# Expert weights loaded one round earlier, and a new order of the last rounds around the routing

### What is the reference?

```python
x = layernorm(x + attn(x))            # q softmax over 16, k softmax over tokens, state = k^T v
x = layernorm(x + xattn(x, ctx))      # softmax attention, 16 heads of 16
g = gelu(x @ wg1 + bg1); probs = softmax(g @ wg2)
top_vals, top_idx = top_k(probs, 2)
h = gelu(einsum('nd,edh->enh', x, w_in)); o = einsum('enh,ehd->end', h, w_out)
y = einsum('ne,end->nd', gates, o)    # gates: top_vals at top_idx, else 0
x = layernorm(x + y)
```

### What does the change do?

The half weights that were loaded, and split, as steps 2 to 17 are now steps 1 to 16; the order among the other steps of the rounds is kept, and the last `ewh` and `ewl` of the tail fall away for one in the first rounds. In the last rounds POOL takes the normalisation power `pw1:15` ahead of the first scatter, and the others stand at other places between the scatters. DVE makes the tables of the first tiles later, `low:0` ahead of group 2's choice, and `QM1:15` ahead of the tables. PE turns tile 0 ahead of `cnt:1`, does `lg:2` after it, and parts `up:0` in two halves with `cnt:2` and the turn of tile 1 between them.

```diff
--- before.py
+++ after.py
@@ -339,7 +339,7 @@
                 one(word, emit)
             for i in range(3, NB - 1):
                 for step, lag in steps:
-                    if 0 <= i - lag < NB + 2 * (step in ("weights", "ewh", "ewl")):
+                    if 0 <= i - lag < NB + (step in ("weights", "ewh", "ewl")):
                         emit(step, i - lag, (i - lag) % 2, (i - lag) // 2)
             for word in tail.split():
                 one(word, emit)
@@ -382,15 +382,16 @@
                     sp.wait_ge(s_xcT, b - 1)
                     sp.wait_ge(s_xb, b - 1)
                     load(half, p)
-                if step == "weights" and b >= 2:
-                    if b >= 4:
-                        sp.wait_ge(s_ewl, b - 3)
+                if step == "weights" and b >= 1:
+                    e, q = (b - 1) // 2, (b - 1) % 2
+                    if b >= 3:
+                        sp.wait_ge(s_ewl, b - 2)
                     else:
                         sp.wait_ge(s_wsp_l, KC * 3)
-                    sp.dma_start(EWF[p].rearrange("p (k n) -> p k n", k=(KC, HC)[p]), (w_in, w_out)[p][half - 1])\
-                      .then_inc(s_ewld[p], 16)
-            pipeline("load:2 weights:2",
-                     "load/0 weights/0", emit, "load:15 weights:15 weights:16 weights:17")
+                    sp.dma_start(EWF[q].rearrange("p (k n) -> p k n", k=(KC, HC)[q]), (w_in, w_out)[q][e])\
+                      .then_inc(s_ewld[q], 16)
+            pipeline("load:2 weights:1 weights:2",
+                     "load/0 weights/0", emit, "load:15 weights:15 weights:16")
 
             def tile_load(t):
                 if t >= NX:
@@ -562,8 +563,8 @@
                      "pw0/2 qn/1 n1/2 xb/0 x1b/2 n2/5 nr/4 qs/0", emit,
                      "pw0:13 qn:14 n1:13 xb:15 x1b:13 n2:10 nr:11 qs:15 "
                      "pw0:14 qn:15 n1:14 x1b:14 n2:11 nr:12 pw0:15 "
-                     "sc:0 sc:1 pw1:15 sc:2 sc:3 sc:4 sc:5 sc:6 sc:7 sc:8 pw2:12 sc:9 sc:10 sc:11 sc:12 sc:13 sc:14 pw2:13 "
-                     "sc:15 sc:16 x1b:15 sc:17 pw2:14 sc:18 sc:19 pw2:15 "
+                     "pw1:15 sc:0 sc:1 sc:2 sc:3 x1b:15 sc:4 sc:5 pw2:12 sc:6 sc:7 sc:8 sc:9 sc:10 sc:11 pw2:13 sc:12 sc:13 sc:14 sc:15 sc:16 "
+                     "pw2:14 sc:17 sc:18 sc:19 pw2:15 "
                      "sc:20 sc:21 sc:22 sc:23 sc:24 sc:25 sc:26 sc:27 sc:28 sc:29 sc:30 sc:31")
 
             def put(t):
@@ -736,10 +737,11 @@
                     if b >= EARLY:
                         act.wait_ge(s_l_ps, 1)
                     copy(GG[:, half % (EARLY // 2), :], bank[B_GH][:, 0:P], s_gcp)
-                if step == "ewh" and b >= 2:
-                    act.wait_ge(s_ewld[p], 8 * b - 8 * p)
-                    act.activation(EW_v[:, half - 1, 0, p, :], EWF[p], ACT.Copy, scale=WSCALE).then_inc(s_ewh, 1)
-            pipeline("XCTh:0 wh:1 XCTh:1 wh:2 qe:0 ke:0 gw:0 qkT:0 qe:1 ke:1 OT:0 K2:0 V2:0 XCTh:2 qkT:1 X1T:0 qe:2 ke:2 OT:1 QM0:0",
+                if step == "ewh" and b >= 1:
+                    e, q = (b - 1) // 2, (b - 1) % 2
+                    act.wait_ge(s_ewld[q], 16 * (e + 1))
+                    act.activation(EW_v[:, e, 0, q, :], EWF[q], ACT.Copy, scale=WSCALE).then_inc(s_ewh, 1)
+            pipeline("XCTh:0 wh:1 XCTh:1 wh:2 qe:0 ke:0 gw:0 qkT:0 qe:1 ke:1 OT:0 K2:0 V2:0 XCTh:2 qkT:1 X1T:0 qe:2 ke:2 OT:1 QM0:0 ewh:1",
                      "ex0/4 ex1/4 ex2/4 ex3/4 XCTh/0 qkT/1 X2T/6 K2/2 X1T/2 MTc/3 V2/2 lns/4 rec/4 ewh/1 "
                           "gcp/6 OT/1 qe/0 ke/0 QM0/2", emit,
                      "ex0:11 ex1:11 ex2:11 ex3:11 XCTh:15 qkT:14 X2T:9 K2:13 X1T:13 MTc:12 V2:13 lns:11 rec:11 ewh:14 gcp:9 OT:14 "
@@ -747,7 +749,7 @@
                      "ex0:12 ex1:12 ex2:12 ex3:12 exps:0 qkT:15 X2T:10 K2:14 X1T:14 MTc:13 V2:14 second:0 lns:12 rec:12 OT:15 "
                      "pcp:0 QM0:14 ewh:15 "
                      "ex0:13 ex1:13 ex2:13 ex3:13 K2:15 X2T:11 lns:13 rec:13 gcp:11 X1T:15 MTc:14 V2:15 ewh:16 QM0:15 "
-                     "ex0:14 ex1:14 ex2:14 ex3:14 MTc:15 lns:14 rec:14 ex0:15 X2T:12 ex1:15 ex2:15 ex3:15 ewh:17 "
+                     "ex0:14 ex1:14 ex2:14 ex3:14 MTc:15 lns:14 rec:14 ex0:15 X2T:12 ex1:15 ex2:15 ex3:15 "
                      "lns:15 rec:15 X2T:13 gcp:13 gelu:1 X2T:14 exps:1 X2T:15 second:1 gcp:15 gelu:2 high:0 "
                      "exps:2 second:2 high:1")
             act.preload_act_table(ACT.Gelu)
@@ -1139,9 +1141,10 @@
                     if past(b, 2):
                         dve.wait_ge(s_x2, b - 1)
                     dve.tensor_tensor(R2[p], bank[B_AO2][:, 0:D], XR[b % 4], ALU.add).then_inc(s_r2, 1)
-                if step == "ewl" and b >= 2:
-                    dve.wait_ge(s_ewh, b - 1)
-                    dve.scalar_tensor_tensor(EW_v[:, half - 1, 1, p, :], EWF[p], WSCALE, EW_v[:, half - 1, 0, p, :],
+                if step == "ewl" and b >= 1:
+                    e, q = (b - 1) // 2, (b - 1) % 2
+                    dve.wait_ge(s_ewh, b)
+                    dve.scalar_tensor_tensor(EW_v[:, e, 1, q, :], EWF[q], WSCALE, EW_v[:, e, 0, q, :],
                                              ALU.mult, ALU.subtract).then_inc(s_ewl, 1)
                 if step == "s2":
                     dve.wait_ge(s_r2, b + 1)
@@ -1182,10 +1185,10 @@
                      "qsum:15 s1:14 krec:15 "
                      "mx0:13 mx1:13 mx2:13 mx3:13 choice1:0 choice2:0 R2:11 s2:11 ewl:14 STm:15 O2T:12 gate1:0 s0:15 dest:0 gate2:0 "
                      "QM1:14 R1:15 s1:15 "
-                     "mx0:14 mx1:14 n1:15 mx2:14 mx3:14 R2:12 s2:12 full:0 O2T:13 nr:13 full:1 QM1:15 full:2 mx0:15 mx1:15 mx2:15 "
-                     "R2:13 n2:12 mx3:15 s2:13 ewl:15 O2T:14 nr:14 ewl:16 R2:14 n2:13 s2:14 ewl:17 O2T:15 nr:15 n2:14 R2:15 s2:15 "
-                     "choice1:1 n2:15 choice2:1 gate1:1 dest:1 gate2:1 "
-                     "choice1:2 low:0 choice2:2 whose:0 gate1:2 dest:2 gate2:2 low:1 whose:1")
+                     "mx0:14 n1:15 mx1:14 mx2:14 mx3:14 R2:12 s2:12 O2T:13 nr:13 QM1:15 full:0 n2:12 mx0:15 mx1:15 mx2:15 "
+                     "mx3:15 R2:13 s2:13 O2T:14 nr:14 n2:13 full:1 full:2 ewl:15 ewl:16 R2:14 s2:14 O2T:15 nr:15 R2:15 s2:15 n2:14 "
+                     "choice1:1 n2:15 choice2:1 gate1:1 dest:1 gate2:1 low:0 "
+                     "choice1:2 choice2:2 gate1:2 dest:2 gate2:2 whose:0 low:1 whose:1")
 
             def hidden_low(t):
                 n = halves(t)
@@ -1353,7 +1356,7 @@
                     pe.wait_ge(s_tables, 4)
                 return pe.value_load(texp[0:1, t:t + 1], min_val=0, max_val=NE - 1)
 
-            def up(t, e):
+            def up(t, e, hs=range(HC)):
 
                 pe.wait_ge(s_tTl, t + 1)
                 if t >= 2:
@@ -1362,11 +1365,12 @@
                 n = halves(t)
                 hc = HC // n
                 wi_h, wi_l = (EW_v[:, e, lo, 0, :].rearrange("p (k h) -> p k h", k=KC) for lo in range(2))
-                for h in range(HC):
+                for h in hs:
                     last = split3(pe, bank[2 * (t % 2) + h // hc][:, h % hc * n * P:(h % hc + 1) * n * P],
                                   lambda c: wi_h[:, c, h * P:(h + 1) * P], lambda c: wi_l[:, c, h * P:(h + 1) * P],
                                   lambda c: TXh[t % 2][:, c, 0:n * P], lambda c: TXl[t % 2][:, c, 0:n * P])
-                last.then_inc(s_up, 1)
+                if HC - 1 in hs:
+                    last.then_inc(s_up, 1)
 
             def down(t, e):
 
@@ -1635,11 +1639,13 @@
                     counts(b)
                 if step == "turn":
                     tile_turn(b)
-                if step == "up":
+                if step == "upa":
                     pe.wait_ge(s_tables, 1)
                     pe.wait_ge(s_ewl, 2 * NE)
                     held[b] = expert_of(b)
-                    up(b, held[b])
+                    up(b, held[b], range(0, HC // 2))
+                if step == "upb":
+                    up(b, held[b], range(HC // 2, HC))
                 if step == "cntpre":
                     counts_of_earlier(b)
             pipeline("xcT:0 qv:0 kk:0 xcT:1 bo:0 bo2:0 qv:1 kk:1 qk:0 mean:0 kv2:0 st:0 oT:0 ao:0 xcT:2 qk:1 st:1 qv:2 kk:2 x1T:0 oT:1 ao:1 q2:0 kv2:1 nat:0",
@@ -1648,7 +1654,7 @@
                      "xcT:15 qk:14 ao2:10 x1T:13 x2T:9 pv:11 mT:12 st:14 qv:15 gh:9 oT:14 kk:15 q2:13 ao:14 sc:12 nat:13 qk:15 lg:0 kv2:14 "
                      "ao2:11 x1T:14 x2T:10 pv:12 mT:13 st:15 oT:15 cnt:0 q2:14 ao:15 sc:13 nat:14 kv2:15 "
                      "x2T:11 ao2:12 pv:13 gh:11 mT:14 x1T:15 q2:15 sc:14 nat:15 ao2:13 pv:14 mT:15 sc:15 x2T:12 ao2:14 pv:15 "
-                     "x2T:13 cntpre:1 gh:13 ao2:15 x2T:14 lg:1 x2T:15 gh:15 cnt:1 lg:2 turn:0 cntpre:2 up:0 turn:1 cnt:2")
+                     "x2T:13 cntpre:1 gh:13 ao2:15 x2T:14 lg:1 x2T:15 gh:15 turn:0 cnt:1 cntpre:2 lg:2 upa:0 cnt:2 turn:1 upb:0")
 
             e, e_next = held[0], expert_of(1)
             for t in range(MAXT):
```

### What did one profiled run look like?

How to read it: one execution, slowest core, us unless ns; L and a number is a source line. 1 busy time by engine, 2 the same in 40 slices (tenths; PEclk the granted TensorE clock), 3 DMA queues, 4 the chain that set the end, 5 groups by cost and what they waited for, 6 DMA issues and landing times. The chain is left out here.

```text
span 413.6 us, 12345 instructions
## 1 busy us (share of the span) xinstructions
PE 343.3 (83%) x4025; PEld 277.7 (67%) x4025; DVE 308.4 (75%) x912; ACT 221.9 (54%) x518; POOL 218.1 (53%) x287
## 2 busy tenths in 40 slices
PE   2977999999999999999988675698999999999100
PEld 1655778777777877777767453577899999887100
DVE  3867788888888988888876877587788755655193
ACT  3425576666667666667665546462644454443044
POOL 8335446766676666757535785645132233422173
PEclk9999899999999999999989888699999999999755
DMA  7620022202220122202102232427442322211493
GB/s 216 198 78 26 2 79 78 72 7 78 80 78 16 65 79 78 77 4 78 54 2 66 105 133 80 141 79 236 129 113 98 92 78 78 85 60 40 156 366 127
DMA packets 21387, 38.35 MB, mean 93 GB/s; under 512 B 3696, under 2 KB 11120, under 8 KB 21328
## 3 DMA queue, kind: packets, MB, share of 16 engines
q1 hardware_dynamic: 16768, 26.06, 20.5%
q0 software_dynamic: 3408, 9.41, 6.3%
q10 hardware_dynamic: 1152, 2.10, 1.4%
HBM read 24.71 MB, written 12.84 MB: 91 GB/s over the span
## 5 line engine op out<-in xcount | busy, mean ns | idle before, releaser
L575 POOL DMA_INDIRECT parts<-QKT,rows_all x39 | 37.6, 964 | 74.5 <-DVE QKT L1207 68.0
L328 PE MATMUL bank<-QS,EW 128*128 128x256 f16 (+1 forms) x384 | 59.4, 257 | 2.7 <-DVE XB L1021 2.7
L491 POOL TENSOR_TENSOR rstd<-veps,neghalf 128x1 f32<-128x1 f32 x48 | 38.0, 791 | 32.7 <-DVE veps L844 32.2
L1382 PE MATMUL bank<-EW,QV 128*128 x312 | 48.6, 273 | 1.5 <-DVE R L1199 0.5
L1199 DVE TENSOR_TENSOR R<-scratch,QV 128x512 f16<-128x512 f32 x39 | 26.6, 691 | 29.4 <-ACT scratch L764 19.8
L328 PE MATMUL bank<-XB,EW 128*128 128x256 f16 (+1 forms) x192 | 47.4, 256 | 0.0
L764 ACT ACTIVATE scratch<-bank 128x512 f32<-128x512 f32 x39 | 23.4, 600 | 39.3 <-PE bank L328 39.3
L328 PEld LDWEIGHTS bank<-QS,EW 128*128 x384 | 36.6, 99 | 7.6 <-issue 3.0
L506 POOL DMA_INDIRECT bkt<-REC,dest x32 | 32.4, 1013 | 17.1 <-issue 11.8
L1126 DVE TENSOR_REDUCE NM<-bank 128x4 bf16<-128x512 f32 x64 | 39.6, 678 | 1.0 <-PE bank L1537 1.0
L699 ACT ACTIVATE rows_all<-bank 128x512 f32<-128x512 f32 x64 | 33.2, 604 | 9.3 <-PE bank L1571 9.3
(11 more groups left out here) (240 smaller groups left out, 936.3 us busy)
## 6 DMA issues: line engine op xcount, KB each, us to landing
scratch<-w_in SPq DMA_DIRECT2D x8, 512.0 KB, 3.4
scratch<-w_out SPq DMA_DIRECT2D x8, 512.0 KB, 3.6
rows_all<-bkt SPq DMA_DIRECT2D x15, 262.0 KB, 3.0
XC<-x SPq DMA_DIRECT2D x16, 128.0 KB, 3.2
XC<-ctx SPq DMA_DIRECT2D x16, 128.0 KB, 3.2
EW<-parts SPq DMA_DIRECT2D x8, 256.0 KB, 6.5
EW<-parts ACTq DMA_DIRECT2D x8, 256.0 KB, 7.1
out<-rows_all SPq DMA_DIRECT2D x8, 256.0 KB, 2.1
```

The costliest lines, as they stand in the source:

```text
L328: last = pe.matmul(dst, a(c), b(c), start=(c == 0 and i == 0), stop=(c == n - 1 and i == 2))
L491: pool.tensor_tensor(rstd[n][p][:], veps[n][p][:], neghalf[:, 0:1], ALU.pow).then_inc(s_rs[n], 1)
L575: pool.indirect_dma_start(parts, bass.IndirectOffsetOnAxis(ap=home[:, t, f:f + 1], axis=0), Y[t % 2][:, f, :], None).then_inc(s_put[t % 2] ...
L1382: last = pe.matmul(bank[4 + t % 2][:, f * D:(f + 1) * D], a[t % 2][:, h, f * P:(f + 1) * P], b[:, h, :], start=(h == 0 and i == 0 and f == 0),
```

### How long did it take before?

| what | value |
|---|---|
| time, median of 3 | 414.74 us (414.71 to 414.88) |
| profiled execution | 415.38 us, span 413.6 us |
| PE, DVE, ACT, POOL busy | 83%, 75%, 54%, 53% of the span |
| `ewh` on ACT, `ewl` on DVE, each of 16 | 1.04 us, 1.22 us |
| last `ewl` | starts at 248.1 us |
| load of a tile of rows, issue to landing | 3.0 us (2.6 to 3.2 in the first seven) |
| first such load issued | 256.8 us |
| PE busy from 295 to 345 us | 50.00 of 50 us |

### Did it help?

The edit hardly moved the run time (+0.38%).

The changed kernel is slower. Over 18 runs of each it took 417.8 us (416.46 to 418.91) against 416.25 us (414.6 to 418.6) for the kernel before in the same comparison; the ratio is 1.0038, with a 95% interval of 1.0022 to 1.0055. That is 1.6 us, from 0.9 to 2.3. The profiled execution took 418.01 us, its span 416.3 us. The one of the kernel before took 415.38 us, 0.9 us under its median, so the two traces lie 2.6 us apart and the medians 1.6 us.

The account below looks back on a forecast made before the run. Two chains of scatters on POOL were taken to bound the kernel where the change acts, with PE nearly full after tile 3. Sum: 414.7 + 3.1 us, some 0.2 us back, 417.6 us; range 413.4 to 420.0 us.

Parts of the forecast that it names:

- the turn of tile 0 delays the count by 3.2 us, and so tile 3 by 3.1 us: On PE, group 1's count waits behind tile 0's turn until near 260.7 us; scatters and tile 3 follow, 3.1 us in all.
- the prediction's strongest rival: POOL's first scatter: its unexplained 3.58 us shrinks behind a power, tile 0 2 to 3 us sooner, 413.0 us; faster 0.22.
- the later tables and the early power let the attention of the last sequences end perhaps 3 us sooner, off the path: Last sequences' attention ends perhaps 3 us sooner, but none of it is on POOL's chain; tile 0 still lands near 260 us.
- the weights earlier are off the path: Last rounds lose 1.04 us of ACT and 1.22 us of DVE to early idle time, none on POOL's chain.
- PE saves up to 1.5 us at tile 1, but only ahead of the wait: Earlier count of group 2 and turn of tile 1 may save 1.5 us of PE, only ahead of the tile 3 wait.

### Why was the prediction right, and which of its steps were not?

**The outcome.** The forecast was slower, 414.7 + 2.9 = 417.6 us, with slower at 0.66. Measured is slower, by a factor of 1.0038 (1.0022 to 1.0055) or 1.6 us, in runs whose median before was 416.25 us. The direction and the place were right. The size was 1.3 us too big. That the forecast time, 417.6 us, lies beside the measured 417.8 us is luck: it started from a median of three that was 1.5 us under the median of 18, and this hid the term's excess. The forecast count near 260.7 us and scatter 20 near 262.9 us lie near the measured 260.06 and 262.30 us by luck too. There is more luck in the direction. The one cause that was forecast, the turn of tile 0 ahead of the count, made 0.90 of the 2.53 us by which the count came late; 1.63 us came from a place in DVE's list that the prediction did not look at. With that place alone put back, and the forecast cause left in, the kernel took 1.001 times the time before (0.9991 to 1.003), which is no measurable loss.

**The main cause.** The last twelve scatters start too late, and tile 3 can't be read back until they have landed. In the changed kernel scatter 20 starts at 262.30 us in place of 259.74, because PE's count of group 1's tokens runs at 260.06 us in place of 257.53. PE then waits 3.00 us for tile 3, where it waited 0.77 us before. Two orders make the count late:

- On DVE, the normalisation of sequence 14 stands behind the residual and the statistics of sequence 15. DVE sat idle 2.17 us with that step ready behind the one it waited on. Sequence 14's transpose, the logits of group 1, the normalisation of sequence 15 and its gate matmul come late in turn: the last of them at 258.11 us in place of 256.48, 1.63 us.
- On PE, the turn of tile 0 stands between that matmul and the count: 259.16 to 260.06 us, 0.90 us. The two make the 2.53 us. With both put back the gate matmul runs at 256.33 us and the count at 257.38 us, as before.

Put back one by one in the changed kernel, the PE order gave a ratio of 1.0002 (0.998 to 1.0023) and the DVE order 1.001 (0.9991 to 1.003); put back together, 0.9955 (0.9934 to 0.9976), with scatter 20 at 259.59 us and all other parts of the change, POOL's order and the earlier weights among them, still in the kernel. So these two orders cost 0.83%, 3.4 us, of which the rest of the change gave back 1.9 us. Put into the kernel before one by one, the DVE order cost 2.3 us (ratio 1.0055, 1.0034 to 1.0077) and the PE order 1.0 us (1.0024, 1.0004 to 1.0044). The Trainium skill says in "PSUM — Partial Sum Buffer", section "Engine vs sequencer instructions", that the queues of ScalarE, VectorE and GpSimd are strictly first in, first out, and that matmuls start and complete in program order. The trace agrees: a ready step waited 2.17 us on DVE behind one that wasn't.

**Step: the turn of tile 0 delays the count by 3.2 us, and so tile 3 by 3.1 us.** The mechanism was right and the term mis-sized twice. First, the prediction held tile 0's rows to land near 260 us, since the same twenty scatters and powers stand ahead of them. The twenty scatters ended 1.5 us sooner, at 252.71 us, and the load of tile 0 was issued at 255.27 us in place of 256.78. In the kernel before the first scatter started 3.1 us after its inputs were ready, with no cause that the profile shows; the power that now stands ahead of it ran inside that time, and the scatter started 2.9 us after its inputs, at 224.33 us. The other 1.2 us came on the way to the last of them: 0.5 us in the gaps between the scatters, where one power fewer stands, and 0.7 us since the scatters themselves took less. This is also what became of the prediction's strongest rival, that the power ahead of the first scatter takes that wait away and tile 0 comes 2 to 3 us sooner: the wait shrank by 0.2 us. Since the rows were there, and PE itself came to the turn late, the turn held the count up by 0.90 us only. Moved alone in the kernel before, it held the count up by 2.72 us, near the 3.2 us of the prediction, and still the time rose by 1.0 us and not by 3. Second, a later scatter isn't a later tile 3 one to one. Before, the load of tile 3 was issued 0.74 us after DVE finished its table, and 3.92 us after the last scatter had ended; in the changed kernel it was issued 2.47 us after the last scatter had ended, so before, the scatters had landed already. The timeline of the kernel before, the table's last step and the load:

```profile
277.69 0.17 DVE L947 TENSOR_SCALAR base<-base_f 128x6 int32<-128x6 f32 x1
...
278.60 0.34 SPq L402 DMA_DIRECT2D rows_all<-bkt  x1
```

The same of the changed kernel:

```profile
276.75 0.17 DVE L949 TENSOR_SCALAR base<-base_f 128x6 int32<-128x6 f32 x1
...
280.06 0.34 SPq L403 DMA_DIRECT2D rows_all<-bkt  x1
```

The last scatter was issued 2.91 us later, the load only 1.46 us: before, the scatters had 1.4 us of slack in front of that load, which waited for the table. The prediction took the 0.77 us that PE waited for the transfer to mean that the scatters set it.

**Step: the later tables and the early power let the attention of the last sequences end perhaps 3 us sooner, off the path.** It was 3.3 us at first: ACT's logarithm of sequence 15 starts at 245.22 us in place of 248.56. It was gone before it reached the routing. DVE had tables and two weight splits (2.36 us at 244.67 us) ahead of sequence 15's step, so that this stood at 248.22 us in place of 249.42: 1.2 us left. Then PE, idle for 2.72 us, ran that attention's output projection at half clock (0.50 from 249 to 255 us), 2.08 us in place of 1.13, and it ended at 251.84 us in place of 252.09: 0.25 us left. And behind it the new place of the normalisation turned that into 1.5 us of loss (sequence 14's transpose at 253.63 us in place of 252.09). The half clock is not the change's alone: the kernel before with only the turn moved ran the same projection in 2.08 us too, behind a wait of 1.28 us. The prediction looked at what was taken from ahead of a step and not at what was put there, and it didn't follow this step of DVE's list at all.

**Step: the weights earlier are off the path.** Right. With that part alone the ratio was 1.0004 (0.9987 to 1.002).

**Step: PE saves up to 1.5 us at tile 1, but only ahead of the wait.** Right in kind: `up` of tile 1 started at 268.51 us in place of 269.37, and the wait for tile 3 took all of it. With the two orders put back the kernel was 1.9 us under the kernel before, but not by this: there too PE waited 2.00 us for tile 3. What came sooner is the load of tile 3, issued at 277.06 us in place of 278.60. Group 2's count ran at 263.36 us in place of 267.13, and DVE had the table ready at 275.27 us in place of 277.86. That used up the scatters' slack. So by the trace it is the earlier count of group 2 that shortens the path once the scatters are no longer late; it was not tried alone.

**What it left out.** After the 3.00 us wait for tile 3, PE ran at half clock for a while. The stretches from 282 to 290 us of the changed kernel, then of the kernel before, with the granted clock ahead of the last two numbers:

```profile
282.00:290.00 8.00, 7.20 (x50) 5.74 (x51) 4.09 (x16) 1.19 (x2) 2.84 (x3) 0.79 0.71 223
```

```profile
282.00:290.00 8.00, 7.53 (x67) 6.50 (x68) 5.54 (x21) 2.60 (x5) 3.96 (x5) 1.00 0.76 259
```

Four matmuls of `down` took 1.03 us there and 0.61 us before. Tile 3's turn was 1.52 us late and tile 4's 2.33 us: 0.8 us came in this stretch at half clock, after the wait. The Trainium skill describes such a case in "TensorE: Matmul & The Clock Gate", section "HAM oscillation — how this bites in real kernels": waits for transfers between groups of matmuls drop the clock, and the next group starts cold. The trace agrees here.

**What stays open.** Which of the two orders costs more is not settled. Put back in the changed kernel, the PE order was worth 1.5 us and the DVE order 1.2 us, each known to about 1.1 us; put into the kernel before, they cost 1.0 and 2.3 us, each known to 0.9 us. How often the half-clock stretch after the wait for tile 3 comes in the changed kernel's other executions, of which there is no profile, isn't known, so its 0.8 us is a reading of one execution.

### What carries over to other kernels?

On engines that run their lists in order, look for a ready step behind one that the engine waits on: the idle time ahead of a row is only cheap if nothing behind that row is ready and wanted. Here one such step cost 2.3 us, and 3.3 us that ACT had gained on the last sequence never reached the routing. When a wait has two causes that end close together, as the scatters and the table ahead of tile 3's load, a delay of one of them is free up to the gap between them; read when each was ready, not only which one the wait is put down to. And a step that waits on a transfer does not belong ahead of a short one that feeds a long chain on another engine.

### What did the runs show of the hardware?

- The first scatter of the kernel before started 3.1 us after DVE had written its last input (221.51 to 224.64 us). With a power of 0.55 us from 223.43 us right ahead of it, it started 2.9 us after its last input all the same (221.39 to 224.33 us). So it was in the profiles of all four kernels with the power there (2.9 us), and of all four without it (3.1 to 3.3 us).
- TensorE fell to its lower level (1.2 GHz of 2.4) after the 3.00 us wait ahead of tile 3 in the changed kernel, and after a wait of 3.04 us in the one with the DVE order put back (granted clock 0.89 from 282 to 290 us). With waits of 2.07 and 2.00 us, in the kernels with the PE order or both put back, it stayed at the upper one (1.00 in that stretch). The wait right ahead doesn't decide it alone: the projection of the last sequence's cross attention ran at the lower level behind waits of 0.92 and 1.28 us (1.97 and 2.08 us, with the weights alone and with the turn alone moved) and at the upper one behind 0.59 us (1.13 us, the kernel before).
- The same early rounds ran with a stretch at half clock (0.57 from 40 to 44 us) in two profiles and without it in a third, in kernels that don't differ there. The first scatter stands 1.2 to 1.3 us earlier in the one without, and 30 us later nothing of that lead is left (256.42 against 256.48 us in the kernel before). A difference of this size between two single profiles is no finding, and a lead read at one place can't be taken off the times at another.
